# VectorE's residual add ahead of the two norms' variance, in the slot that has both

### Which function is being tuned?

```python
x = _L0_conv_ref(x, raw_kernel, bias)              # lat * x + bias + x
t = _to_tokens(x)                                  # 64 x 3025 x 96
t = t + _L1_attn_ref(_ln_t(t), ...)                # w1, relu, fft, gate, ifft, w2
t = t + _L1_ffn_ref(_ln_t(t), W1, b1, W2, b2)      # 96 -> 384 -> 96

def _ln_t(v, eps=1e-5):
    m = jnp.mean(v, axis=-1, keepdims=True)
    s = jnp.var(v, axis=-1, keepdims=True)
    return (v - m) / jnp.sqrt(s + eps)
```

### What was edited?

In VectorE's program the residual add of a slot is issued ahead of `variance`. Only slots with `c == 6` have both, 64 of them with a residual add (the others have one of the two). What every operation computes is unchanged; `result_stats`, which reads the residual's result, stays where it was.

```diff
             for g in SLOTS_G:
                 k, c = (g + 2) // NS, g % NS
+                if here(g - RES):
+                    residual(g - RES)
                 if c == 6 and 0 <= k < B + 5:
                     variance(k)
-                if here(g - RES):
-                    residual(g - RES)
                 if 1 <= c <= 5 and 0 <= g // NS + 1 < B:
                     token_stats(g // NS + 1, c - 1)
```

### What did one profiled run look like?

How to read it: one execution, slowest core, us unless ns; L and a number is a source line. 1 busy time by engine, 2 the same in 40 slices (tenths; PEclk the granted TensorE clock), 3 DMA queues, 4 the chain that set the end, 5 groups by cost and what they waited for, 6 DMA issues and landing times.

```text
span 5082.0 us, 121784 instructions
## 1 busy us (share of the span) xinstructions
PE 4747.4 (93%) x40842; PEld 4227.9 (83%) x40842; DVE 3785.3 (74%) x10870; ACT 3808.6 (75%) x7819; POOL 2488.9 (49%) x2603
## 2 busy tenths in 40 slices
PE   8999994699999999999999999999999999999974
PEld 7888884488888888888888888888888888888853
DVE  3444443247888888888888888888888888888884
ACT  3444442378888888888888888888888888888853
POOL 2335432144555555555555555555555555555542
PEclk9999997599999999999999999999999999999985
DMA  6777775256666666666666666666666666666541
GB/s 204 246 226 242 239 234 153 81 161 179 174 180 175 172 176 177 178 176 177 177 174 176 178 176 179 177 179 175 179 173 174 178 176 179 176 177 175 156 115 30
DMA packets 781423, 893.15 MB, mean 176 GB/s; under 512 B 236243, under 2 KB 689292, under 8 KB 768652
## 3 DMA queue, kind: packets, MB, share of 16 engines
q1 hardware_dynamic: 780556, 885.27, 63.5%
q10 hardware_dynamic: 264, 0.10, 0.0%
HBM read 500.64 MB, written 384.61 MB: 174 GB/s over the span
## 4 chain that ended last, share of the span: by engine, by line
PE 68%; DVE 8%; ACT 3%; issue 3%; DMA 0%; POOL 0%; DVEq 0%; POOLq 0%
PE ps L1021 12%; PE ps L1046 10%; PE ps L1033 10%; PE ps L1062 6%; PE ps L1061 6%; PE ps L1073 6%; PE ps L1085 5%; PE ps L1111 4%; PE ps L1122 4%; PE ps L1098 3%; PE ps L1133 1%; ACT ps L791 1%; DVE gv L946 1%; ACT spec L786 1%; DVE mean L896 1%
## 5 line engine op out<-in xcount | busy, mean ns | idle before, releaser
L721 POOL TENSOR_SCALAR gv<-gv 96x400 f32<-96x400 f32 (+1 forms) x512 | 599.6, 1171 | 1675.8 <-DVE xn L961 1587.6
L838 ACT ACTIVATE y<-ps 128x1089 f16<-128x1089 f32 (+1 forms) x512 | 572.9, 1119 | 328.7 <-PE ps L1111 328.7
L340 PE MATMUL cps<-toep,xin 114*128 114x190 f32 (+2 forms) x3456 | 775.9, 339 | 44.2 <-issue 25.5
L1046 PE MATMUL ps<-hid,fa 121*128 121x384 f32 (+1 forms) x2048 | 734.1, 441 | 82.9 <-DVE t L985 70.6
L1021 PE MATMUL ps<-fb,acol 100*96 100x100 f32 x7936 | 786.5, 252 | 15.0 <-DVE spec L953 14.5
L1021 PEld LDWEIGHTS ps<-fb,acol 100*96 100x96 f32 x7936 | 724.9, 164 | 25.3 <-issue 25.0
L286 ACT ACTIVATE xo<-cps 128x180 f32<-128x180 f32 (+3 forms) x576 | 367.4, 638 | 451.0 <-PE cps L343 451.0
L317 DVE SCALAR_TENSOR_TENSOR xo<-cps,xo 128x180 f32<-128x180 f32 (+3 forms) x576 | 362.7, 630 | 459.2 <-ACT xo L286 458.7
L1033 PE MATMUL ps<-w1t,xnt 97*121 97x192 f32 x3200 | 702.9, 330 | 0.7 <-ACT xnt L829 0.7
L1061 PE MATMUL ps<-w2t,spec 97*100 97x96 f32 x3968 | 673.2, 252 | 4.7 <-ACT y L838 4.7
L1062 PE MATMUL ps<-w2t,spec 96*100 96x96 f32 x3968 | 675.8, 252 | 0.0
(11 more groups left out here) (105 smaller groups left out, 10581.5 us busy)
## 6 DMA issues: line engine op xcount, KB each, us to landing
a_d<-arow SPq DMA_DIRECT2D x448, 288.0 KB, 3.9
acol<-a_d SPq DMA_DIRECT2D x192, 600.0 KB
xin<-in_items SPq DMA_DIRECT2D x96, 1008.0 KB
g_d<-mixed SPq DMA_DIRECT2D x256, 300.0 KB
tok<-x_d SPq DMA_DIRECT2D x64, 1134.4 KB
out<-o_sb SPq DMA_DIRECT2D x448, 136.1 KB
x_d<-xo SPq DMA_DIRECT2D x48, 990.0 KB, 11.9
grow<-g_d SPq DMA_DIRECT2D x128, 312.0 KB, 11.2
```

Of the source, the lines that this page charges most:

```text
L340: last = nc.tensor.matmul(ps[2 * (m % DEEP)][:, (r0 - o0) * GC:(r1 - o0) * GC], xb, toep[e % 2][0:GP, c, at * GC:(at + r1 - r0) * GC], sta ...
L721: nc.gpsimd.tensor_scalar(v, v, 0.0, None, ALU.max).then_inc(v_cut, 1)
L838: nc.scalar.activation(y16[n % 2][:, :, 0:w], ps[:, MIXP:MIXP + FM, 0:w], ACT.Copy).then_inc(y16_ready, 1)
L1046: nc.tensor.matmul(ps[0:M, ROW, 0:(s1 - s0) * H], fa[:, :], hid[part][:, 0:s1 - s0, :].rearrange("p j h -> p (j h)"), start=True, stop=Tru ...
```

### How fast was the old version?

| | before |
|---|---|
| time, median of 3 runs | 5087.42 us (5086.44 to 5088.37) |
| span of the profiled execution | 5082.0 us |
| TensorE (PE) busy | 4747.4 us, 93% |
| TensorE weight loads (PEld) busy | 4227.9 us, 83% |
| VectorE (DVE) busy | 3785.3 us, 74% |
| ScalarE (ACT) busy | 3808.6 us, 75% |
| GpSimd (POOL) busy | 2488.9 us, 49% |
| mean granted TensorE clock | 0.964 |

### What happened to the run time?

The edit hardly moved the run time (-0.45%).

The kernel after took 5063.93 us (median of 8 runs, 5045.34 to 5076.16), the kernel before 5087.36 us (8 runs). The ratio is 0.9955, with a 95% interval of 0.9940 to 0.9971: 15 to 31 us faster.

What follows compares the result with a forecast made beforehand. TensorE was taken to set the mixer stage's pace; a 1.1 us stall removed less a new one of about 0.5 us gave 64 x 0.65 = 42 us, so 5045 us, between 5016 and 5078.

Steps and rivals of the forecast that it cites:

- The stall in this slot: TensorE's `rows` (L1046) waiting for the bank the residual add frees: 1.1 us each, at most 70.6 us, would go.
- VectorE first loses 0.5 us: At the slot's start, VectorE waits for TensorE from 3015.47 to 3016.00, 0.5 us that the variance had filled.
- The variance gets shorter: Moved later, VectorE's 2.98 us variance meets less of GpSimd, ends near 3018.5; VectorE gains about 0.5 us.
- The new stall at the next residual: Next slot's residual ends near 3025.9, TensorE wants it near 3025.4: new stall of about 0.5 us per image.
- the sum: Removed stall less new stall, a gain of 0.6 to 0.7 us per image: 64 x 0.65 = 42 us.
- The way to a slower kernel: Variance keeps 2.98 us, next residual holds TensorE 0.4 us longer: 26 us, 5113 us; slower by over 0.2%: chance 0.08.

### Why was the prediction right in its direction and too high in its sum?

The main cause of the measured gain: with the new order VectorE's work ends 0.32 us per image earlier at the next slot's residual add, which sets TensorE's pace there, and TensorE's period fell by just that, from 61.64 to 61.32 us. It ends earlier because the variance, issued later, meets less of GpSimd's work. The stall that the change visibly removes is worth four times as much, and three quarters of it come back one slot later. (`rows` are TensorE's matmuls that need the bank freed by the residual add, `columns` those ahead of them; `inverse_rows` are the matmuls that fill it, and the single times below count from their start; `result_stats` is what VectorE does behind the residual add and the variance.)

- **The stall in this slot goes: right, and it was larger than read.** The wait was read as 1.1 us per image. TensorE's interval between two `inverse_rows` fell by 1.34 us (8.80 to 7.46 us), and the row of the wait, 1.13 us, misses some of it: it counts from the recorded end of `columns` (2.84 us), but where nothing holds `rows` they start 0.16 us before that end (2.68 us).
- **VectorE first loses 0.5 us waiting for the bank that TensorE fills: right.** From its last operation of the slot before to the residual's start the trace of after has 0.48 us; counted from `inverse_rows` in both traces VectorE starts its slot's work 0.57 us later (0.85 against 0.28 us).
- **The variance gets shorter as it meets less of GpSimd: right in kind, the size too large.** It fell from 2.98 to 2.21 us, 0.77 us; about 1 us had been counted on. Its first operation, 0.85 us before, took 0.50 us, its second 0.23 in place of 0.78 us, its fourth 0.19 in place of 0.62 us, but its third became 0.78 us in place of 0.23 us, beside GpSimd's second addition. The sum for VectorE is 0.77 - 0.57 + 0.13 = 0.33 us early (0.32 us in the trace) and not 0.5 us. The 0.13 us are the residual's own: 0.60 us from its start to the next operation's where `result_stats` waits for its result, 0.47 us where the variance does not. With GpSimd's two additions cut to 8 of 96 channels the variance took 1.46 us and the period fell by another 0.75 us, which shows both the cause of its length and that its length is paid in full.
- **The new stall at the next residual: foreseen, but mis-sized; this is the step that failed.** The prediction gave 0.5 us, the trace has 1.01 us: 0.73 us in front of `rows`, and 0.29 us in front of `columns`, which waits for VectorE's last gate operation and was not in the sum at all. The sum took the removed stall less an estimated new one, 0.65 us net. Three things make up the missing 0.5 us: `rows` start 0.15 us behind the end of the residual that they wait for, which the sum left out; VectorE was 0.32 us early and not 0.47 us; and TensorE was 1.34 us early and not 1.13 us. The sum had passed a tighter bound. Before the change, TensorE's `rows` of the next slot already started 0.14 us behind the end of that residual, and this is not slack: after the change it is 0.15 us, in a place where TensorE does wait for it. From the one slot's `rows` to the next slot's TensorE needed 7.35 us, and VectorE from residual to residual 7.36 us. So no more could be gained than the time by which that residual comes earlier: 0.5 us by the prediction's estimate, 0.32 us as measured. With 57 to 60 images that is 18 to 19 us in place of 42 us.
- **The way to a slower kernel was real.** The prediction's other side was a variance that keeps its length. With four more small operations behind the new order (0.64 us on VectorE) the period rose by 0.64 us, to 61.96 us, which is 0.32 us above before, although the removed stall stayed away.

That the chain through the rest of the norms' work is the holder was shown by moving that rest behind the next residual: TensorE's waits for the residual fell from 34.3 us to none and the kernel took 5043.5 us. Of the 0.73 us per image only 0.29 us arrived, since VectorE's gate operations one slot later then held `columns`. With GpSimd's two additions beside the variance cut to 8 of 96 channels, old and new order took 60.61 and 60.57 us per image: there the new order is worth next to nothing, and the gain hangs on what GpSimd does beside the variance. What the order costs by itself, the 0.57 us of later start less 0.13 us at the residual, has to be won back from it.

The Trainium skill, page "SBUF — State Buffer", section "Who interferes with whom", has VectorE operations with two SBUF inputs contend with GpSimd operations that read SBUF, through ports that one of the two holds as an exclusive lock. This trace agrees: before, the first two operations of the variance, both with SBUF inputs, end 0.10 us behind the end of a GpSimd instruction (1.13 against 1.03 us, 1.83 against 1.73 us). The same section says that an operation with at most one SBUF input, outside the two-port modes, does not contend: the residual add, which reads PSUM and one SBUF tile, took 0.56 us both alone (before) and beside two GpSimd instructions (after). The variance's fourth operation also has a single SBUF input and did become long beside GpSimd (0.62 against 0.19 us); whether it runs in such a mode no row shows. For the order the section says that issue order decides who blocks. That is not plain here: the variance's first operation before started at 0.28 us, ahead of GpSimd's scale (0.37 us) but behind a GpSimd addition that ran until 0.40 us, and it was the one that took 0.85 us.

Still open is the rest of the median's 23 us beyond the 18 us of the periods; it lies inside the interval of the measurement. A kernel with the new order and the same additions thinned one slot later, at a period of 61.33 us, took 5064.32 us (10 runs) where the kernel before took 5083.24 us beside it (13 runs): 18.9 us.

### What carries over to other kernels?

A stall that a reordering removes is worth at most what the next common point of the two engines comes earlier, so follow the engine that was waited for up to the next place where the other needs it. If the released operation there starts as close behind the end of the releasing one as where it does wait (0.15 us here), there is no slack, even where the profile books no wait. And when small operations of VectorE take three times as long as their neighbours, look at what GpSimd has in flight before counting waits: beside what they run can matter more than what they stand in front of.

### What did the runs show of the hardware?

- A VectorE operation on 121 x 50 elements with two SBUF inputs took 0.23 us where it began in a gap between GpSimd's instructions and up to 0.85 us beside one, ending about 0.1 us behind it; one with a single SBUF input took 0.19 and 0.62 us; shrinking two GpSimd additions from 288 to 24 elements per partition (0.73 and 0.79 us to 0.22 and 0.23 us) shortened seven VectorE operations by 0.75 to 1.04 us in all.
- Three VectorE operations on 128 x 364 fp16 elements (L921), with one SBUF input each, took 1.46 us beside GpSimd's two full additions and 0.79 us beside the thinned ones.
- Which of two neighbouring operations pays is not fixed: with the old order and the thinned additions the first went free (0.24 us) and the second paid (0.72 us), though GpSimd's scale started at the same 0.37 us behind the start of `inverse_rows` as in the kernel before, where the first had taken 0.85 us, and GpSimd's addition ahead of it ended at the same 0.40 us. Why was not found out.
- From the end of a VectorE operation to the start of the matmul that waits for it the traces have 0.15 us at every one of the places compared.
